# Two stand-alone norm and rounding stages moved into neighbouring stages, and softmax sums by two products, in a four-layer attention and feed-forward kernel

## The edit

Three things change. The context norm is done inside the causal self-attention of layer 1: its statistics in that stage's prologue, its transposes and copies in the epilogue. The rounding of all four three-level weight matrices is done inside the feed-forward that follows layer 1's cross-attention (`net2`): sums in the prologue, levels in batch 0, the three rounding passes at the ends of batches 13, 14 and 15. In the causal self-attention the addition of key halves on GpSimd is gone, and the product with ones is made over each key half and accumulated.

```diff
 def wide_self_attention(nc, g, name, cfg):
@@ vector
+            def context_statistics():
+                cfg.context.loaded(dve)
+                for t in range(ctx_tiles):
+                    dve.bn_stats(g.ctx_stats[:, t, :], g.ctx_tok[:, t, :]).then_inc(s.ctx_stats, 1)
+            def context_normalised():
+                dve.wait_ge(s.ctx_mean, ctx_tiles)
+                dve.wait_ge(s.ctx_rstd, 1)
+                for t in range(ctx_tiles):
+                    dve.tensor_scalar(g.ctx_tok[:, t, :], g.ctx_tok[:, t, :], g.ctx_mv[:, t, 0:1], g.ctx_rstd[:, t:t + 1],
+                                      ALU.subtract, ALU.mult).then_inc(s.ctx_norm, 1)
             def prologue():
...
-                for m in range(2):
-                    project(m, m, "q")
-                    project(m, m, "k")
+                project(0, 0, "q")
+                context_statistics()
+                project(0, 0, "k")
+                dve.wait_ge(s.ctx_stats, ctx_tiles)
+                for t in range(ctx_tiles):
+                    dve.bn_aggr(g.ctx_mv[:, t, :], g.ctx_stats[:, t, :]).then_inc(s.ctx_mean, 1)
+                project(1, 1, "q")
+                project(1, 1, "k")
...
             def epilogue():
+                context_normalised()
                 reciprocals(B - 1)
                 final(B - 1, 1)
@@ gpsimd
-            def add_keys(n, h):
-                exps = prob[h % (2 * HG)]
-                pool.wait_ge(s.masked, H * n + h + 1)
-                pool.tensor_tensor(out=exps[:, 0:T], in0=exps[:, 0:T], in1=exps[:, T:2 * T],
-                                   op=ALU.add).then_inc(s.summed, 1)
...
-                    for j in range(HG):
-                        add_keys(n, HG * gr + j)
@@ scalar
+            def context(k):
+                act.wait_ge(s.ctx_full, k + 1)
+                act.activation(g.ctxnT[:, k * 4 * NT:(k + 1) * 4 * NT, :], SC[k][:, :].rearrange("p (b k) -> p b k", k=TC),
+                               ACT.Identity, scale=cfg.context.gain, bias=cfg.context.shift)
@@ tensor
             def denominators(n, gr):
                 bank, first = O[gr % 2], HG * (gr % 2)
-                pe.wait_ge(s.summed, H * n + HG * (gr + 1))
-                for j in range(HG):
-                    last = product(bank, j, slice(T, 2 * T), g.ones[:, 0:SLOT], prob[first + j][:, 0:T], stop=True)
+                pe.wait_ge(s.exp_done, H * n + HG * (gr + 1))
+                for t in range(NT):
+                    for j in range(HG):
+                        last = product(bank, j, slice(T, 2 * T), g.ones[:, 0:SLOT], prob[first + j][:, t * T:(t + 1) * T],
+                                       stop=t == NT - 1)
                 last.then_inc(s.pv_done, 1)
...
+            def context():
+                pe.wait_ge(s.ctx_norm, ctx_tiles)
+                pe.wait_ge(s.exp_done, H * B)
+                for t in range(ctx_tiles):
+                    for rows in (slice(0, CC), slice(CC, P)):
+                        mm = pe.matmul(SC[t // 4][rows, (t % 4) * P:(t % 4 + 1) * P], g.ctx_tok[:, t, :], g.ident[:, :],
+                                       start=True, stop=True)
+                    if t % 4 == 3:
+                        mm.then_inc(s.ctx_full, 1)
             def epilogue():
                 numerators(B - 1, G - 1, 1)
                 denominators(B - 1, G - 1)
+                context()
                 out(B - 1, 1)

 def feed_forward(nc, g, name, cfg):
@@ vector
+            def absolute_sums():
+                for loaded in cfg.ternary.loaded:
+                    loaded(dve)
+                for i, (src, _dst, _level, _op) in enumerate(pairs):
+                    dve.tensor_reduce(g.tern_sum[:, i:i + 1], src, AX_X, ALU.add, apply_absolute_value=True
+                                      ).then_inc(s.sums, 1)
...
+            ternary_step = {0: levels, B - 3: scaled, B - 2: rounded, B - 1: clipped} if cfg.ternary else {}
...
+                if isinstance(n, int) and n in ternary_step:
+                    ternary_step[n]()
@@ tensor
+            def totals():
+                pe.wait_ge(s.sums, len(pairs))
+                pe.matmul(OUT[1][:, T:T + len(pairs)], g.ones[:, :], g.tern_sum[:, :], start=True, stop=True
+                          ).then_inc(s.total, 1)
             def body(n, p):
                 if has(n, 1):
                     hidden(n + 1, 1 - p)
+                if cfg.ternary and isinstance(n, int) and n == 0:
+                    totals()
                 output(n, p)
+                if cfg.ternary and isinstance(n, int) and n == 0:
+                    pe.wait_ge(s.mean, len(pairs))

-def normalise_context(nc, g, w, v):
...
-def ternary_weights(nc, g, name, w, sem, value, pairs, mode):
...
```

More of the change, by code:

```diff
@@ L936, in wide_self_attention @@
         s = sem_space(nc, ctx, name, "a_full a_free b_full b_free negmax_ready scores_ready exp_done "
-                      "masked summed pv_done o_free gathered recip_done shared heads_normed v_ready bias_added")
+                      "masked pv_done o_free gathered recip_done shared heads_normed v_ready bias_added "
+                      "ctx_stats ctx_mean ctx_veps ctx_rstd ctx_norm ctx_full")
+        ctx_tiles = B * TC // P
         sb, two = scratch(nc, ctx)
@@ L1120, in prologue @@
                     front_pool(pool, g, cfg, m)
+                pool.memset(g.ctx_half[:, :], -0.5).then_inc(s.ctx_veps, 1)
+                pool.wait_ge(s.ctx_mean, ctx_tiles)
+                pool.tensor_scalar(g.ctx_veps[:, :], g.ctx_mv[:, :, 1], EPS, None, ALU.add).then_inc(s.ctx_veps, 1)
+                pool.wait_ge(s.ctx_veps, 2)
+                pool.tensor_tensor(out=g.ctx_rstd[:, :], in0=g.ctx_veps[:, :], in1=g.ctx_half[:, :],
+                                   op=ALU.pow).then_inc(s.ctx_rstd, 1)
             per_batch(pool, prologue, body, lambda: normalise(B - 1, 1))
@@ L1185, in body, with epilogue @@
                     shift(n + 1, 1 - p)
-            per_batch(act, prologue, body, lambda: raw_heads(B - 1, G - 1, 1))
+            def context(k):
+                act.wait_ge(s.ctx_full, k + 1)
+                act.activation(g.ctxnT[:, k * 4 * NT:(k + 1) * 4 * NT, :], SC[k][:, :].rearrange("p (b k) -> p b k", k=TC),
+                               ACT.Identity, scale=cfg.context.gain, bias=cfg.context.shift)
+            def epilogue():
+                raw_heads(B - 1, G - 1, 1)
+                for k in range(ctx_tiles // 4):
+                    context(k)
+            per_batch(act, prologue, body, epilogue)
         @block.tensor
@@ L1640, in feed_forward @@
     extra = len(cfg.residuals) - 1
+    pairs = cfg.ternary.pairs if cfg.ternary else []
     deep_lead = cfg.lead and len(cfg.lead.norms) > 1
@@ L1643, in feed_forward @@
         s = sem_space(nc, ctx, name, "xt_full xt_ready hidden_full hidden_ready out_full "
-                      "residual_a residual_b target_ready")
+                      "residual_a residual_b target_ready sums total mean recip scaled rounded")
         hT = scratch(nc, ctx)[1]("hT", [P, HT, T])
@@ L1675, in prologue, with levels, scaled, rounded @@
                     activate(0, 0)
+                if cfg.ternary:
+                    absolute_sums()
+            def absolute_sums():
[4 more added lines that the diff above has]
+                                      ).then_inc(s.sums, 1)
+            def levels():
+                dve.wait_ge(s.total, 1)
+                for i, (_src, _dst, level, op) in enumerate(pairs):
+                    dve.tensor_scalar(level, OUT[1][:, T + i:T + i + 1], 1.0 / (C * 512), EPS, ALU.mult, op
+                                      ).then_inc(s.mean, 1)
+                dve.wait_ge(s.mean, len(pairs))
+                for i, (_src, _dst, level, _op) in enumerate(pairs):
+                    dve.reciprocal(g.tern_recip[:, i:i + 1], level).then_inc(s.recip, 1)
+            def scaled():
+                dve.wait_ge(s.recip, len(pairs))
+                for i, (src, _dst, _level, _op) in enumerate(pairs):
+                    dve.tensor_scalar(src, src, g.tern_recip[:, i:i + 1], ROUND, ALU.mult, ALU.add).then_inc(s.scaled, 1)
+            def rounded():
+                dve.wait_ge(s.scaled, len(pairs))
+                for src, _dst, _level, _op in pairs:
+                    dve.tensor_scalar(src, src, ROUND, 1.0, ALU.subtract, ALU.min).then_inc(s.rounded, 1)
+            def clipped():
+                dve.wait_ge(s.rounded, len(pairs))
+                for src, dst, _level, _op in pairs:
+                    dve.tensor_scalar(dst, src, -1.0, None, ALU.max)
+            ternary_step = {0: levels, B - 3: scaled, B - 2: rounded, B - 1: clipped} if cfg.ternary else {}
             def ahead(n, p):
@@ L2627, in build @@
         g.ctxnT, ctxT = sb("ctxnT", [P, B, TC]), sb("ctxT", [P, B, TC])
-        g.tern_sum, g.tern_recip = sb("tern_sum", [P, 2]), sb("tern_recip", [P, 2])
+        g.tern_sum, g.tern_recip = sb("tern_sum", [P, 4]), sb("tern_recip", [P, 4])
```

(18 more changed lines are left out.)

## What the kernel has to compute

```python
def _mha(x, y, ...):                     # layer 1, H=16, D=32
    xn, yn = _ln(x, lnx_g, lnx_b), _ln(y, lny_g, lny_b)
    ...
    a = softmax(einsum('bhsd,bhtd->bhst', q, k) * D ** (-0.5), axis=-1)
    if causal:
        a = a * mask                     # the sums are over all keys
    o = einsum('bhst,bhtd->bhsd', a, v)
    ...
x = x + _mha(x, x, a1..., causal=True)
x = _ln(x, ln2_g, ln2_b)
return x + _mha(x, ctx, a2..., causal=False)

def _quantize(W):                        # layer 1's feed-forward
    gamma = mean(abs(W))
    return clip(round(W / (gamma + 1e-5)), -1.0, 1.0)

def weight_quant_fake(w):                # layer 2's feed-forward
    scale = 1.0 / clip(mean(abs(w)), 1e-5)
    return clip(round(w * scale), -1.0, 1.0) / scale
```

## Baseline

| what | value |
|---|---|
| median of three runs | 2592.07 us (2589.72 to 2598.88) |
| the profiled execution | 2589.66 us, its span 2587.9 us |
| granted TensorE clock, mean | 0.882 of full speed |
| busy, share of the span | PE 76%, DVE 66%, POOL 38%, ACT 36% |
| GpSimd adding key halves (L1090, 256 times) | 179.9 us busy |
| GpSimd masking in the same stage (L1084, 256 times) | 98.6 us busy |
| VectorE row maxima in the same stage (L1002, 256 times) | 164.3 us busy |

### Its profile

The page is one execution under the profiler, slowest core; times in us unless marked ns, Lnnn a source line. Parts: engine busy times, 40 slices in busy tenths (PEclk is TensorE's granted clock), DMA queues, the critical chain, the costliest instruction groups (busy, mean ns, idle before and its releaser), DMA issues. The chain is left out here.

```text
span 2587.9 us, 52645 instructions
## 1 busy us (share of the span) xinstructions
PE 1970.2 (76%) x17188; PEld 1283.6 (50%) x17188; DVE 1707.2 (66%) x4347; ACT 943.4 (36%) x1963; POOL 995.9 (38%) x1735
## 2 busy tenths in 40 slices
PE   2898877759999677777758789887777222599966
PEld 1555544446666344444447566676544111377642
DVE  2666657764445565656623699836677899588779
ACT  0443433332222344444434344441133344355521
POOL 3444331010000477777764344453211355344410
PEclk9999978859999799999989799999888555599969
DMA  4000000000000010000100000000000000000000
GB/s 130 2 0 0 1 2 1 0 1 1 0 0 30 2 28 19 18 18 19 27 19 1 12 1 0 1 0 33 1 1 0 1 0 0 1 1 0 1 5 28
DMA packets 23691, 25.95 MB, mean 10 GB/s; under 512 B 4704, under 2 KB 19488, under 8 KB 23456
## 3 DMA queue, kind: packets, MB, share of 16 engines
q1 hardware_dynamic: 23584, 24.58, 3.8%
HBM read 13.04 MB, written 2.10 MB: 6 GB/s over the span
## 5 line engine op out<-in xcount | busy, mean ns | idle before, releaser
L1002 DVE TENSOR_REDUCE negmax<-bank 128x2 f32<-128x512 f32 x256 | 164.3, 684 | 96.9 <-PE bank L1227 96.8
L1434 POOL TENSOR_TENSOR E<-E,recips 128x512 f32<-128x512 f32 x128 | 133.8, 1045 | 235.4 <-DVE recips L1393 235.2
L1090 POOL TENSOR_TENSOR prob<-prob 128x256 f32<-128x256 f32 x256 | 179.9, 734 | 0.0
L1149 ACT ACTIVATE prob<-bank 128x512 f32<-128x512 f32 x256 | 132.2, 603 | 121.5 <-PE bank L1250 121.4
L401 POOL TENSOR_SCALAR_AFFINE_SELECT prob<-prob 128x256 f32<-128x256 f32 x256 | 99.7, 406 | 194.4 <-ACT prob L441 194.2
L320 DVE TENSOR_REDUCE negmax<-bank 128x2 f32<-128x512 f32 (+1 forms) x192 | 122.9, 683 | 66.4 <-PE bank L502 66.4
L163 POOL TENSOR_SCALAR veps<-mv 128x2 f32<-128x2 f32 x160 | 35.3, 220 | 337.4 <-DVE mv L194 326.3
L1577 PE MATMUL bank<-KX,xT 128*128 128x512 f32 x256 | 144.6, 650 | 23.3 <-ACT KX L1488 17.9
L1084 POOL TENSOR_SCALAR_AFFINE_SELECT prob<-prob 128x256 f32<-128x256 f32 x256 | 98.6, 411 | 155.0 <-ACT prob L1149 150.7
L441 ACT ACTIVATE prob<-bank 128x384 f32<-128x384 f32 x256 | 106.3, 496 | 123.4 <-PE bank L528 123.4
L165 POOL TENSOR_TENSOR rstd<-veps,minus_half 128x2 f32<-128x2 f32 x192 | 136.8, 713 | 16.0
(11 more groups left out here) (346 smaller groups left out, 5232.9 us busy)
## 6 DMA issues: line engine op xcount, KB each, us to landing
shared<-recips SPq DMA_DIRECT2D x64, 128.0 KB, 3.2
out_x<-X SPq DMA_DIRECT2D x16, 128.0 KB, 1.8
row_tile<-in_rows SPq DMA_DIRECT2D x1, 1792.0 KB, 13.9
weights_first<-in_L_w SPq DMA_DIRECT2D x3, 512.0 KB, 5.8
sums<-Oraw SPq DMA_DIRECT2D x64, 16.0 KB, 1.7
ctxT<-in_ctxT SPq DMA_DIRECT2D x2, 256.0 KB, 9.7
weights_first<-in_L_w SPq DMA_DIRECT2D x2, 256.0 KB, 5.0
weights_second<-in_L_w SPq DMA_DIRECT2D x2, 256.0 KB, 3.1
```

Of the source, the lines that this page charges most:

```text
L1002: dve.tensor_reduce(negmax[:, qt, :].rearrange("p (g j) -> p g j", g=G)[:, g0:g0 + 2, 2 * jp + odd], two_groups(bank), AX_X, ALU.max, nega ...
L1090: pool.tensor_tensor(out=exps[:, 0:T], in0=exps[:, 0:T], in1=exps[:, T:2 * T], op=ALU.add).then_inc(s.summed, 1)
L1149: act.activation(prob[h % (2 * HG)][:, 0:512], SC[h % HG][:, :], ACT.Exp, scale=cfg.scale).then_inc(s.exp_done, 1)
L1434: pool.tensor_tensor(out=by_head(E[u]), in0=by_head(E[u]), in1=recips[u][:, :].unsqueeze(2).to_broadcast([P, HU, TC]), op=ALU.mult).then_i ...
```

## Expected

In the self-attention neither TensorE nor GpSimd was taken as saturated; TensorE's order ties it to VectorE and ScalarE emptying its two banks. 2592 − 20 (moves) + 3 (sums) = 2575 us, range 2556 to 2592.

## On the chip

The kernel now needs 1.1% less time.

| kernel | median | runs | lowest to highest |
|---|---|---|---|
| before | 2593.49 us | 6 | 2589.72 to 2600.47 us |
| changed | 2567.39 us | 6 | 2553.55 to 2575.82 us |

The ratio is 0.9887, with a 95% interval of 0.9849 to 0.9925: 29 us less by the ratio (19 to 39), 26 us by the medians. The profiled execution of the changed kernel took 2572.18 us and is thus one of its longer ones.

What follows compares the result with a forecast made beforehand.

Steps and rivals of the forecast that it cites:

- The stages that stand alone: Context norm and two weight roundings between barriers: 22.9 us go, about 1 us statistics and 2 us rounding return; about 20 less.
- The added products fill waits: Self-attention on TensorE: most of the 41 us of added products fills existing waits, some 10 us lengthens the stage.
- The other way that was named: Self-attention: waits only move, all 41 us lie on the path, 2609 us; slower by over 0.3% was given 0.09.
- GpSimd's additions give back 7 us: Self-attention: 171 us of additions go, TensorE waited only 4.1 for them; 7 us return from GpSimd waits and shorter tail.

## Review

### Why the prediction was right in the time and wrong in one term

The change made the kernel 29 us faster (ratio 0.9887, interval 0.9849 to 0.9925; medians 2593.49 and 2567.39 us). Two causes carry it. Taking three small stages from between barriers gave about 20 us: with only the context norm and the weight rounding moved, the kernel took 20.6 us less. Freeing GpSimd of the key additions gave about 18 us, of which the added products took 8 back: with only the sums changed the kernel took 10.8 us less. The forecast of 2575 us came within 8 us of the measured median because the larger part, the moved stages, was right; the sums alone were put 14 us too high.

- **The stages that stand alone, 22.9 us gone and about 3 us coming back, about 20 us less: right.** With the moves alone it was 20.6 us less (13 to 25). In the trace, the context stage's 11 us are gone from the path and its work, now in the self-attention, left that stage at 513.7 us, so it is hidden. The rounding gave back more than the 2 us set for it: the last rounding pass on VectorE stands ahead of the last store of its feed-forward, which started 3.2 us after the last products where it had started right behind them (0.04 us).
- **The added products fill waits and cost some 10 us of their 41: nearly right.** Against a kernel that makes one product and leaves the second key half out, two products cost 7.7 us in the time and 4.4 us in the stage of the profiled runs: TensorE was busy for 19.5 us more of it and idle for 15.2 us less. In the changed kernel the busy time of these products rose by 30 us, and the waits ahead of the maxima fell from 39.2 to 19.9 us. The other way that was named, all added products on the path and 2609 us, did not come.
- **GpSimd's additions give back 7 us, as TensorE waits only 4.1 us for them: wrong, and this term gave the sums the wrong sign.** The sums were put at 3 us more and gave 10.8 us less. Additions gone with one product left took 18.5 us off. When two products made the sums and GpSimd made as many additions on a tile that no matmul reads, the gain was gone (2597.61 us for 2584.05 us without them). The step that failed was to price an engine's work by the wait for its result. The rest of the price stood under VectorE's name. VectorE copies the values right behind its scale of the first norm, which was slow beside GpSimd's work: TensorE's wait for this copy fell from 13.4 to 5.2 us when the additions went and one product stayed. GpSimd also makes the second norm's inverse deviations, from which VectorE makes the normalised tile that TensorE transposes, and came to them straight from a row of additions, masks and a bias addition: TensorE's wait for this tile fell from 26.2 to 22.4 us. In the same two traces the stage is 20.0 us shorter. TensorE was idle for 9.5 us less, as some other waits grew, and busy for 10.5 us less with the same instructions, at a granted clock of 0.92 for 0.90; whether that clock belongs to the freed GpSimd or to the single execution stays open.
- **That GpSimd's order is on the path is shown by delaying it.** In the kernel before, one wait that put a gap of 0.94 us ahead of GpSimd's bias addition raised the time by 17.5 us. It made VectorE's scale fast, and yet VectorE's wait for the inverse deviations went from 4.3 to 21.9 us, and the spacing of the batches from about 29.4 to 30.7 us.
- **The price of running side by side.** VectorE's scale of the norm took 0.61 us beside GpSimd's work in the kernel before and 0.29 us without the additions. The Trainium skill, "SBUF — State Buffer", section "Who interferes with whom", says that a VectorE instruction with two inputs in SBUF contends with a GpSimd instruction that reads SBUF. The trace agrees for the bulk work: scale and centring have two such inputs, and took 0.48 to 0.92 us where masks, or a bias addition and masks, ran beside them. It does not agree for the smallest: beside GpSimd's inverse deviations, which read SBUF too, centring kept its 0.34 us. With the scale down to 0.29 us and the additions left in place TensorE's wait for the values fell to 5.3 us, but the kernel got slower, not faster, as the inverse deviations came later. So the slow scale was the largest share of the waits that the additions caused. How the time divides stays open, since no run takes the contention away without delaying GpSimd.
- **The profile of the changed kernel shows only 17 us less (spans 2587.9 and 2570.5 us), although the runs show 26 to 29.** That execution was one of the longer ones. In it the self-attention took 511.3 us, against 498.1 us in the profile with the sums alone, and nearly all of the difference is TensorE's busy time (399.2 for 386.7 us, 2 us of it the context's transposes) at a granted clock of 0.92 for 0.93; its idle time was the same (112.0 and 111.3 us). A cross-attention that the change doesn't touch took 5.8 us more than before at a granted clock of 0.94 instead of 0.95. Judging the sums by that one pair of profiles would have made them worth 2 us.

### What to carry to other kernels

A wait of the main engine for an engine's result is not the price of that engine's work. Follow each in-order engine for all that it serves, above all small results (here 128x2 inverse deviations per batch) that stand behind bulk work. Look at who made the tile that the named engine delivered late, and at what ran beside that engine when it was slow. To price such work, keep its time and take away its readers: if the gain goes, it was the occupancy that counted.

### What the runs showed of the hardware that was not expected

- A VectorE scale of 128x128 f32 took 0.29 us with GpSimd idle, about 0.48 us beside a GpSimd mask and about 0.73 us beside a mask and a bias addition. Centring took 0.34 us beside the inverse deviations (two elements per partition), which did not slow it, and 0.92 us in the 11 of 28 cases of the changed kernel in which a bias addition and then a mask ran beside it; in 15 others a bias addition overlapped part of it, and it kept its 0.34 us.
- From 930 to 1250 us, within the self-attention, the granted clock was 0.88 in the kernel whose transposes waited 43.1 us over the stage, 0.94 in the kernel before (24.4 us) and 0.97 with the sums alone (21.0 us). It does not follow this wait closely: with the additions kept on an unread tile it was 0.96, though the transposes waited 24.3 us.
